# Expert stage of an attention and mixture-of-experts kernel: transposed hidden activations from copied weights, loops written out, 39 blocks

### Which function is being tuned?

```python
scores = softmax(xf @ gate_w.T)
_, sel = top_k(scores + expert_bias, 2)          # T = 2048 tokens, E = 8 experts
order = argsort(sel.reshape(-1), stable=True)    # 4096 rows, sorted by expert
routed = xf[order // 2] * top_scores[order][:, None]
for e in range(8):                               # rows of expert e
    h = silu(xe @ w1[e]) * (xe @ w3[e])          # 128 -> 352
    out = out + h @ w2[e] * m                    # 352 -> 128
out = zeros_like(xf).at[token_idx].add(routed_out)
```

### What does the change do?

Up and gate are computed transposed: a block of weights (128 x 128, the last one 96 columns wide) is the stationary operand, and the transposed rows move, so that the hidden activations come out with the hidden index on the partitions. The three transposes of h fall away, with the copies out of PSUM behind them: the product writes `f_hT` directly. VectorE copies w1 and w3 of the block's expert to a fixed buffer of two places, one block ahead, at an address that it loads to a register. Silu and the product take 384 columns instead of 352. The hardware loops are written out, and there are 39 blocks, the most that 4096 rows in 8 groups can fill, instead of 40.

```diff
-NBLK = T * TOPK // P + E
+NBLK = (T * TOPK + E * (P - 1)) // P
...
+        f_w = late_use[:, 0:4 * F].rearrange("p (s j f) -> p s j f", s=2, j=2)
+        f_up, f_gate = [st[:, s, 0:FC * P] for s in (0, 1)], [st[:, s, 0:FC * P] for s in (2, 3)]
...
# VectorE
-            def copy_hT(j, s, guard):
-                dve.wait_ge(f_hT_ready, j + 1)
-                if guard:
+            def copy_weights(j):
+                e = dve.value_load(blk_tab[0:1, 0, j:j + 1], min_val=0, max_val=E - 1)
+                if j >= 2:
+                    dve.wait_ge(f_gate_ready, j - 1)
+                for k, w in enumerate((w1, w3)):
+                    V.tensor_copy(f_w[:, j % 2, k, :], w[:, bass.ds(e, 1), :].rearrange("p e f -> p (e f)")).then_inc(f_w_copied, 1)
+
+            dve.wait_ge(expert_w_loaded, 16 * 4 * E)
+            dve.wait_ge(tab_done, 1)
+            copy_weights(0)
+            for j in range(NBLK):
+                if j + 1 < NBLK:
+                    copy_weights(j + 1)
+                dve.wait_ge(f_silu_done, j + 1)
+                dve.wait_ge(f_gate_ready, j + 1)
+                if j >= 2:
                     dve.wait_ge(f_out_ready, j - 1)
-                V.tensor_copy(f_hT[:, s % 2, 0:FC - 1, :], f_hT_bank.rearrange("p (c q) -> p c q", c=FC - 1)).then_inc(f_hT_copied, 1)
...
-                    V.tensor_tensor(f_h[:, s % 2, :], f_silu[:, s % 2, :], f_gate[s % 2], ALU.mult).then_inc(f_h_done, 1)
...
+                V.tensor_tensor(f_hT[:, j % 2].rearrange("p c q -> p (c q)"), f_silu[:, j % 2, :], f_gate[j % 2], ALU.mult).then_inc(f_h_done, 1)
...
# ScalarE
-            copy_xT(0, 0)
-            expert_blocks(0, first=True)
-            with act.Fori(1, NBLK // UNROLL - 1) as it:
-                expert_blocks(it)
-            expert_blocks(NBLK // UNROLL - 1, final=True)
-            copy_tail(NBLK - 1, UNROLL - 1)
-            copy_out(NBLK - 1, UNROLL - 1, NBLK // UNROLL - 1)
+            copy_rows_T(0)
+            for j in range(NBLK):
+                act.wait_ge(f_up_ready, j + 1)
+                if j >= 2:
+                    act.wait_ge(f_h_done, j - 1)
+                nc.scalar.activation(f_silu[:, j % 2, :], f_up[j % 2], ACT.Silu).then_inc(f_silu_done, 1)
+                if j + 1 < NBLK:
+                    copy_rows_T(j + 1)
+                if j:
+                    copy_out(j - 1)
+            copy_out(NBLK - 1)
...
# TensorE
+            def hidden_T(j, k, dst, ready):
+                for c in range(FC):
+                    n = min(P, F - c * P)
+                    last = M.matmul(dst[0:n, c * P:(c + 1) * P], f_w[:, j % 2, k, c * P:c * P + n], f_xT[:, j % 2, :], start=True, stop=True)
+                last.then_inc(ready, 1)
+
+            def down(j):
+                e = pe.value_load(blk_tab[0:1, 0, j:j + 1], min_val=0, max_val=E - 1)
                 pe.wait_ge(f_h_done, j + 1)
...
-            rows_T(0, 0, 0, first=True)
-            expert_blocks(0, first=True)
-            with pe.Fori(1, NBLK // UNROLL - 1) as it:
-                expert_blocks(it)
-            expert_blocks(NBLK // UNROLL - 1, final=True)
-            pe.wait_ge(f_tail_copied, NBLK - 1)
-            h_T(NBLK - 1, UNROLL - 1, alone=True)
-            down(NBLK - 1, UNROLL - 1, expert(NBLK - 1))
+            rows_T(0)
+            for j in range(NBLK):
+                pe.wait_ge(f_xT_copied, j + 1)
+                pe.wait_ge(f_w_copied, 2 * j + 1)
+                if j >= 2:
+                    pe.wait_ge(f_silu_done, j - 1)
+                hidden_T(j, 0, f_up[j % 2], f_up_ready)
+                if j + 1 < NBLK:
+                    rows_T(j + 1)
+                pe.wait_ge(f_w_copied, 2 * j + 2)
+                if j >= 2:
+                    pe.wait_ge(f_h_done, j - 1)
+                hidden_T(j, 1, f_gate[j % 2], f_gate_ready)
+                if j:
+                    down(j - 1)
+            down(NBLK - 1)
```

More of the change, by code:

```diff
@@ L82 @@
 PLACES = 4
-UNROLL = 8
-PER_PASS = UNROLL // PLACES
 def quads_of(n):
@@ L341, in build @@
         after = carve(probs[:, :, :, :].rearrange("p a g t -> p (a g t)"))
-        f_in, f_dst, f_xT, f_silu, f_h = after(PLACES, W), after(2 * PLACES, 4), after(2, P), after(2, F), after(2, F)
+        f_in, f_dst, f_xT, f_silu = after(PLACES, W), after(2 * PLACES, 4), after(2, P), after(2, FC * P)
         f_hT, f_out = after(2, FC, P), after(PLACES, D)
[L344 to L348, removed]
+        f_w = late_use[:, 0:4 * F].rearrange("p (s j f) -> p s j f", s=2, j=2)
+        f_up, f_gate = [st[:, s, 0:FC * P] for s in (0, 1)], [st[:, s, 0:FC * P] for s in (2, 3)]
+        f_xT_bank, f_out_bank = maxbank[0][:, 0:P], [acc[:, 0:D], side[:, 0:D]]
         x_loaded = [sem(f"x_loaded{i}") for i in range(TILES)]
@@ L379, in build @@
         f_dst_kept, f_xT_ready, f_xT_copied, f_up_ready, f_gate_ready, f_silu_done, f_h_done = (sem(s) for s in ("f_dst_kept", "f_xT_ready", "f_xT_copied", "f_up_ready", "f_gate_ready", "f_silu_done", "f_h_done"))
-        f_hT_ready, f_hT_copied, f_tail_copied, f_out_ready, f_out_copied = (sem(s) for s in ("f_hT_ready", "f_hT_copied", "f_tail_copied", "f_out_ready", "f_out_copied"))
+        f_w_copied, f_out_ready, f_out_copied = sem("f_w_copied"), sem("f_out_ready"), sem("f_out_copied")
         y_loaded = [sem(f"y_loaded{i}") for i in range(TILES)]
@@ L496, in _ @@
             sp.wait_ge(scattered, 16 * BLOCKS * TOPK)
[L498 to L510, removed]
+            for j in range(NBLK):
+                row = sp.value_load(blk_tab[0:1, 1, j:j + 1], min_val=0, max_val=XS_ROWS - P)
+                if j >= PLACES:
+                    sp.wait_ge(f_xT_ready, j - PLACES + 1)
+                    sp.wait_ge(f_dst_kept, j - PLACES + 1)
+                sp.dma_start(f_in[:, j % PLACES, :], xs_dram[bass.ds(row, P), :]).then_inc(f_loaded[j % PLACES], 16)
             for s in range(PLACES):
-                sp.wait_ge(f_stored[s], 16 * NBLK // PLACES)
+                sp.wait_ge(f_stored[s], 16 * len(range(s, NBLK, PLACES)))
             yv = yt_dram[0:T * TOPK, :].rearrange("(i b p k) d -> i p b (k d)", b=BPT, p=P, k=TOPK)
@@ L789, in _, with copy_rows_T @@
             nc.scalar.activation(act_scratch[:], minus_half[:, 0:1], ACT.Silu)
-            def copy_xT(j, s):
+            def copy_rows_T(j):
                 act.wait_ge(f_xT_ready, j + 1)
-                nc.scalar.activation(f_xT[:, s % 2, :], f_xT_bank, ACT.Copy).then_inc(f_xT_copied, 1)
-            def copy_tail(j, s, guard=True):
-                act.wait_ge(f_xT_ready, j + 3)
-                if guard:
-                    act.wait_ge(f_out_ready, j - 1)
-                nc.scalar.activation(f_hT[0:F_LAST, s % 2, FC - 1, :], f_tail_bank, ACT.Copy).then_inc(f_tail_copied, 1)
@@ L803, in copy_out @@
-            def copy_out(j, s, it, guard=True):
-                act.wait_ge(f_out_ready, j + 1)
[L805 to L824, removed]
@@ L826, in _ @@
-            copy_xT(0, 0)
-            expert_blocks(0, first=True)
-            with act.Fori(1, NBLK // UNROLL - 1) as it:
-                expert_blocks(it)
-            expert_blocks(NBLK // UNROLL - 1, final=True)
-            copy_tail(NBLK - 1, UNROLL - 1)
-            copy_out(NBLK - 1, UNROLL - 1, NBLK // UNROLL - 1)
+                if j >= 2:
+                    act.wait_ge(f_gate_ready, j - 1)
+                nc.scalar.activation(f_xT[:, j % 2, :], f_xT_bank, ACT.Copy).then_inc(f_xT_copied, 1)
@@ new lines, in copy_out @@
+            def copy_out(j):
+                act.wait_ge(f_out_ready, j + 1)
+                if j >= PLACES:
+                    act.wait_ge(f_stored[j % PLACES], 16 * (j // PLACES))
+                nc.scalar.activation(f_out[:, j % PLACES, :], f_out_bank[j % 2], ACT.Copy).then_inc(f_out_copied, 1)
+            copy_rows_T(0)
[8 more added lines that the diff above has]
+                    copy_out(j - 1)
@@ L1048, in _ @@
             V.tensor_scalar(blk_tab[:, 0, :], blk_f[:, 0, :], float(E - 1), None, ALU.min).then_inc(tab_done, 1)
-            def copy_hT(j, s, guard):
-                dve.wait_ge(f_hT_ready, j + 1)
-                if guard:
-                    dve.wait_ge(f_out_ready, j - 1)
-                V.tensor_copy(f_hT[:, s % 2, 0:FC - 1, :], f_hT_bank.rearrange("p (c q) -> p c q", c=FC - 1)).then_inc(f_hT_copied, 1)
[L1057 to L1065, removed]
-                    V.tensor_tensor(f_h[:, s % 2, :], f_silu[:, s % 2, :], f_gate[s % 2], ALU.mult).then_inc(f_h_done, 1)
-            expert_blocks(0, first=True)
-            with dve.Fori(1, NBLK // UNROLL) as it:
-                expert_blocks(it)
-            copy_hT(NBLK - 1, UNROLL - 1, True)
+            def copy_weights(j):
[13 more added lines that the diff above has]
+                if j >= 2:
+                    dve.wait_ge(f_out_ready, j - 1)
+                V.tensor_tensor(f_hT[:, j % 2].rearrange("p c q -> p (c q)"), f_silu[:, j % 2, :], f_gate[j % 2], ALU.mult).then_inc(f_h_done, 1)
             for i in range(TILES + 1):
```

(17 more changed lines are left out.)

### What did one profiled run look like?

How to read it: one execution, slowest core, us unless ns; L and a number is a source line. 1 busy time by engine, 2 the same in 40 slices (tenths; PEclk the granted TensorE clock), 3 DMA queues, 4 the chain that set the end, 5 groups by cost and what they waited for, 6 DMA issues and landing times.

```text
span 697.3 us, 12107 instructions
## 1 busy us (share of the span) xinstructions
PE 592.5 (85%) x3977; PEld 269.3 (39%) x3978; DVE 472.5 (68%) x1057; ACT 387.2 (56%) x895; POOL 162.6 (23%) x252
## 2 busy tenths in 40 slices
PE   4857799999999899999999989999994089899940
PEld 2433344434344343433343433333322056666630
DVE  7677699889988889989888798896003423333315
ACT  1314557565677566666776666677991234444323
POOL 4662410100520100700000007000000424444435
PEclk9969999999999999999999999999997579999985
DMA  5431222011021010201000000000000211111123
GB/s 159 146 112 36 87 80 69 5 50 49 15 67 49 2 49 0 62 22 49 1 20 1 2 1 29 6 1 1 1 1 1 63 47 51 47 54 46 47 90 111
DMA packets 35379, 30.14 MB, mean 43 GB/s; under 512 B 4402, under 2 KB 33148, under 8 KB 35324
## 3 DMA queue, kind: packets, MB, share of 16 engines
q1 hardware_dynamic: 30480, 22.92, 11.5%
q0 software_dynamic: 2304, 4.79, 2.0%
q10 hardware_dynamic: 2540, 1.72, 0.8%
HBM read 12.87 MB, written 6.91 MB: 28 GB/s over the span
## 4 chain that ended last, share of the span: by engine, by line
PE 65%; DVE 15%; issue 10%; POOL 4%; DMA 3%; ACT 2%; SPq 1%; ACTq 0%; POOLq 0%; DVEq 0%
PE bank L1230 15%; PE scoresT L1215 13%; PE bank L1154 10%; DVE mpart L907 8%; PE scoresT L1154 5%; PE bank L1304 5%; PE scoresT L1318 4%; PE scoresT L1325 4%; PE scoresT L1217 1%; PE bank L1294 1%; PE bank L1156 1%; POOL KA L539 1%; POOL routed_rows L610 1%; DVE stats L921 1%; DMA QA<-mT 1%
## 5 line engine op out<-in xcount | busy, mean ns | idle before, releaser
L750 ACT ACTIVATE probs<-scoresT 128x512 f32<-128x512 f32 (+3 forms) x640 | 297.8, 541 | 135.9 <-PE scoresT L1215 67.2
L907 DVE TENSOR_REDUCE mpart<-bank 128x1 f32<-128x512 f32 (+3 forms) x432 | 248.0, 603 | 39.8 <-PE bank L1156 23.2
L1215 PE MATMUL scoresT<-QA,KA 110*128 110x512 bf16 (+3 forms) x640 | 215.1, 351 | 4.7 <-DMA QA<-mT 4.0
L1154 PE MATMUL bank<-KA,QA 107*128 107x512 bf16 (+3 forms) x432 | 150.9, 353 | 12.3 <-DVE mpart L907 7.8
L1230 PE MATMUL bank<-probs,vaug 128*9 128x512 f32 (+3 forms) x1280 | 147.3, 532 | 0.1
L907 DVE TENSOR_REDUCE mpart<-scoresT 128x1 f32<-128x512 f32 (+1 forms) x208 | 125.6, 604 | 16.6 <-PE scoresT L1156 10.1
L1215 PEld LDWEIGHTS scoresT<-QA,KA 110*128 110x128 bf16 x640 | 61.9, 98 | 97.9 <-ACT probs L750 58.1
L1154 PE MATMUL scoresT<-KA,QA 107*128 107x512 bf16 (+1 forms) x208 | 73.3, 353 | 5.2 <-DVE mpart L907 4.8
L1154 PEld LDWEIGHTS bank<-KA,QA 107*128 107x128 bf16 x432 | 42.2, 98 | 77.5 <-DVE mpart L907 55.3
L588 POOL CAST msplit<-negm 128x16 bf16<-128x16 f32 x16 | 3.1, 197 | 261.5 <-DVE negm L914 261.5
L1217 PE MATMUL scoresT<-mask_kq,identb 128*128 128x128 bf16 x256 | 55.6, 222 | 0.0
(11 more groups left out here) (157 smaller groups left out, 559.0 us busy)
## 6 DMA issues: line engine op xcount, KB each, us to landing
KA<-late_use SPq DMA_DIRECT2D x27, 128.0 KB
QA<-pro SPq DMA_DIRECT2D x108, 32.0 KB
pro<-in_L_ffn_w SPq DMA_DIRECT2D x16, 176.0 KB, 2.4
probs<-routed_rows SPq DMA_DIRECT2D x40, 66.0 KB, 1.9
pro<-const_cos_sin SPq DMA_DIRECT2D x8, 256.0 KB
pro<-expert_rows SPq DMA_DIRECT2D x4, 512.0 KB, 5.5
QA<-pro SPq DMA_DIRECT2D x18, 64.0 KB
xres<-in_L_attn_x SPq DMA_DIRECT2D x4, 256.0 KB, 7.8
```

Source lines behind the costliest of these rows:

```text
L750: nc.scalar.activation(probs[:, t % 2, hh, q0:QT], st[:, st_bank(m), q0:QT], ACT.Exp, scale=SCALE).then_inc(exp_done, 1)
L907: V.tensor_reduce(mpart[:, n % 4, c, bb * G + hh:bb * G + hh + 1], max_bank(k)[:, 0:w], X, ALU.max).then_inc(max_read, 1)
L1154: last = M.matmul(dst[:, 0:w], QA[0:SPAN, h, bb * P:(bb + 1) * P], KA[0:SPAN, h, c * QT:c * QT + w], start=True, stop=True)
L1215: last = M.matmul(dst[:, q0:QT], KA[0:ROWS, h, bass.ts(kb, P)], QA[0:ROWS, h, q0:QT], start=True, stop=True)
```

### How fast was the old version?

| | before |
|---|---|
| time, median of 3 runs | 699.69 us (698.02 to 699.92) |
| profiled execution: its time | 699.23 us |
| its span in the profile | 697.3 us, 12107 instructions |
| TensorE matmuls (PE) | 592.5 us busy, 85% of the span |
| VectorE (DVE) | 472.5 us, 68% |
| ScalarE (ACT) | 387.2 us, 56% |
| GpSimd (POOL) | 162.6 us, 23% |
| expert stage, first to last matmul | about 560 to 671 us of the span |

### What happened to the run time?

Faster: a run takes 3.5% less time than it did.

| | before | after |
|---|---|---|
| time, median | 699.45 us (698.02 to 699.92, 4 runs) | 675.46 us (672.46 to 676.75, 4 runs) |
| span of the profiled execution | 697.3 us | 672.4 us |
| expert stage, first to last matmul in the profile | 111.7 us | 86.2 us |
| one block, in the middle of the stage | 2.49 us | 2.11 us |

The ratio of the times is 0.9649, with a 95% interval of 0.9627 to 0.9672: 24.0 us less. The stage alone became 25.5 us shorter in the two profiles; from its last matmul to the end of the span it is 25.6 us before and 25.8 us after.

The account below looks back on a forecast made before the run. TensorE was taken to bound the expert stage. Loop boundaries 6.8 us, one block 2.5 and 0.05 us in each of 39 blocks, 2 us, summed to 11.3 us less: 688.4 us, range 683 to 695.

Parts of the forecast that it names:

- loop boundaries and one block: Expert stage on TensorE: four hardware-loop boundaries go, 6.8 us, and one block of work, 2.5 us.
- three transposes a block: TensorE, every expert block: three transposes go, each half of 0.22 us, so 0.33 us less a block.
- up and gate six passes each: TensorE, every block: up and gate become six 128-column passes, estimated at 0.73 us each, 0.28 us more a block together.
- TensorE is the limit, VectorE's new work stays off the path: Expert stage: TensorE paces blocks; VectorE's two weight copies and wider product make 1.6 us, under TensorE's 2.4.
- the strongest way to a longer time: VectorE's register load holds it 1.6 us, pacing blocks at about 3.2 us; time near 718 us; slower given 0.07.
- Down left as it was, at 0.86 us: Down matmul on TensorE, every block: 0.86 us in the chain, with no saving counted; its first weight load is held back.

### Why the prediction had the direction right and the size half

The change took 24.0 us (699.45 to 675.46) where 11.3 were forecast, and the time lies below the range of 683 to 695. The main cause of the gain is that a block of the expert stage became shorter on TensorE, which paces it before and after: 2.49 to 2.11 us a block, 0.38 x 39 = 14.8 us. Three transposes fewer gave 0.33 us of a block, a wait of down that went with them 0.19, and up and gate took back 0.14. The rest is the loops and the dropped block. A pass, below, is one matmul instruction of the trace, of 128 columns.

| part | forecast, us | shown, us | by |
|---|---|---|---|
| loop boundaries and one block | -9.3 | -10.6 (-8.3 to -12.8) | the kernel with this alone took 690.58 us against 701.21 |
| three transposes a block | -12.9 | -12.4 | put back into the changed kernel, they made it 688.16 us |
| down's wait for the copies of h | 0 | -8.3 | taken away on top of the loops, the time fell from 690.58 to 682.33 us (by the stage alone 6.3) |
| up and gate six passes each | +10.9 | +5.5 | starts in the timelines: 0.59 to 0.60 us before, 0.66 to 0.67 after, 0.14 x 39 |

The shown terms add up to 25.8 us less where 24.0 were measured; the difference of 1.8 lies within the interval of the first of them alone.

- **TensorE is the limit, VectorE's new work stays off the path: right.** Two copies take 0.60 us a block and the product 0.55: 1.15 us, where at most 1.6 had been allowed for them. With 0.24 us for the register load and its wait, which that bound left out, VectorE has 1.4 us of work in a block of 2.11. What the prediction named as the strongest way to a longer time, a register load that holds VectorE for 1.6 us, did not come. That TensorE still paces the stage is shown by three transposes put back: each block took their full 0.33 us longer.
- **Loop boundaries and one block, 9.3 us: right within the noise.** The kernel before with its loops written out and 39 blocks, and nothing else changed, took 10.6 us less, and a block stayed at 2.49 us. That alone made the kernel faster, so the direction did not hang on the sizes of the other terms. The sum left out that down, too, took longer in the first block behind each boundary, by 0.07 to 0.25 us in the chain of waits, 0.8 us together.
- **The three transposes, 0.33 us a block: right.** Three transposes without copies or waits, put back into the changed kernel, lengthened a block from 2.11 to 2.44 us.
- **Down left as it was, at 0.86 us: the step that failed.** The prediction saw that something held back the first weight load of down, used this to price up and gate, and did not ask what it was, so it put the end of that wait at nothing. It was the wait for the copy of h out of PSUM, which the change drops with the transposes: with the loops written out, VectorE's copy ended at 606.87 us and the weight load began at 607.04. When down in that kernel multiplied the h of the first two blocks again, so that it waited for no copy, and all the work was still done, gate and down together went from 1.46 to 1.27 us and a block from 2.49 to 2.30. In the changed kernel down reads what VectorE's product wrote, which is there 1.2 us before its weight load, and takes 0.67 us. The wait is worth 0.19 x 39 = 7.4 us by the timelines, 8.3 us by the times and 6.3 us by the length of the stage in the two profiles (37 blocks were freed of it there).
- **Up and gate at 0.73 us: mis-sized.** They take 0.66 to 0.67, six times 0.111 us, the pace of a transpose. The estimate lay between that pace and that of down, and the pace of down was not one of passes but held the wait. So one mistake was made twice: 7.4 us not credited, and 0.07 x 2 x 39 = 5.5 us charged too much; together 12.9 us, about the 12.7 by which the forecast fell short. The range missed for the first of the two: its low end of 683 us had up and gate at the 0.66 us that they took, and down still at 0.86.

The wait did not show in TensorE's busy share, which read 20.00 of 20 us in the stretch with the loops written out, and among TensorE's waits only once, with 0.6 us at the last block. It showed in three other places: the idle time of the weight loads ahead of down (0.49 us in a block, with no releaser named, and 0.11 to 0.19 once down needed no copy), down's six passes at 0.86 us beside transposes at 0.11 us a pass, and the copy's end 0.15 to 0.17 us ahead of the weight load.

### What carries over to other kernels?

When two groups of the same shape run at different paces in one stage (0.111 us a pass and 0.127 to 0.14), suspect a wait in the slower one, as here; price new work at the faster one, and ask whether the change removes what the slower one waits for. Dropping an operation also drops the handover behind it: here three transposes took their 0.33 us with them and 0.19 us more, the wait for a copy that another engine made of their result. And a chain that ends on another engine does not say that this engine paces the stage: putting work back on the suspected engine, and seeing all of it return, does.

### What did the hardware show beside that?

Each of the four boundaries of the hardware loop of eight blocks (entry, two turns, exit) stopped TensorE for 1.2 to 1.6 us, and the next matmul took 0.26 us longer; with the loops of all engines written out no such stop is left in the trace. What in a boundary takes the time was not tried apart. GpSimd's scatters took 978 ns each from 580 to 640 us in the kernels without the weight copies, and 1041 to 1046 ns in the two with them; the cause was not tried apart, and it lies off the path here.
